# A GRU and a mixture of experts on one core: maxima by small matmuls, first tile at step 52, low halves by GpSimd

## The chip, the core and the metric

The kernel runs on one core of one Trainium2 chip. The metric is the device time of one launch in microseconds. The kernel before takes 1592.62 us, the median of 3 runs (1589.61 to 1595.33).

## What is computed

A GRU with 512 features runs over 256 time steps for 16 sequences. Each state (a token) then goes to its two best experts of eight, whose results are weighted and added to the input.

```python
def cell(h, x):
    gi = x @ W_ih + b_ih
    gh = h @ W_hh + b_hh
    i_r, i_z, i_n = jnp.split(gi, 3, axis=-1)
    h_r, h_z, h_n = jnp.split(gh, 3, axis=-1)
    r = jax.nn.sigmoid(i_r + h_r)
    z = jax.nn.sigmoid(i_z + h_z)
    n = jnp.tanh(i_n + r * h_n)
    h_new = (1.0 - z) * n + z * h
    return (h_new, h_new)
...
topk_s, topk_i = jax.lax.top_k(scores, TOP_K)          # TOP_K = 2, E = 8, H = 352
...
for e in range(E):
    h = jax.nn.silu(jnp.einsum('btd,hd->bth', x, W1[e])) * jnp.einsum('btd,hd->bth', x, W2[e])
    y = y + w[..., e:e + 1] * jnp.einsum('bth,dh->btd', h, W3[e])
x = x + y
```

## The kernel before, in words

**Two halves.** Every float32 matrix is scaled by a power of two and held as two float16 halves: a high one (scaled and rounded) and a low one (what rounding lost). A product is three matmuls of halves. The scale comes from a magnitude: ScalarE sums absolute values over each partition (`x_magnitude`, `wi_magnitude`, `prep`), GpSimd takes the greatest of the 128 sums (`partition_all_reduce`, in `most_of_x` and in lines 582, 593, 610, 618), VectorE makes the scale (`powers`). ScalarE then writes the high half (a scaled copy, lines 663, 675, 705) and VectorE the low half (raw x scale - high, one operation, lines 871, 883, 922).

**The recurrence.** Step t is `recur(t)` on TensorE: 96 small matmuls into `gr_ps`, `gn_bank`, `gz_ps`. Then VectorE and ScalarE take turns (`gru_step`, `gru_acts`): reduction `rpre`, sigmoid `rs`, product `rh`, `npre`, tanh, `nmh`, `znh`, and the new state as halves `hlog` and as `h_now`. Of VectorE's ten operations three read PSUM (line 939) and seven read two SBUF operands. Each engine's queue is in order and written out by hand: what stands behind a step's GRU work on an engine (a pass over expert weights, for one) stands ahead of the next step's.

**Beside it.** Every 4 steps TensorE projects 64 further tokens in two batches ("G", `project`, in the third and fourth step of four). Every 8 steps a group of 128 tokens is turned, scored and ranked ("R1", "R2"), GpSimd appends the tokens to the experts' lists in HBM (`append`) and finds which list pages have become full (`grow`, some 18 small operations). x comes in units of 128 tokens: SP loads it (`load_x`), ScalarE takes its magnitude at step 0 of 8, VectorE its scale at step 3, the halves follow at 4 and 5.

**Expert weights** are made in the first steps, `MAG_AT[e]` being the step at which expert e's three sums begin; high halves follow four steps later, low halves one step after those. The raw weights lie where the halves of later experts will go (`RAW_SLOT`), so some loads wait for the halves of an earlier expert (`RAW_AFTER`).

**Tiles.** A tile is a page of 128 tokens of one expert; there are 71. From step `FIRST` = 48 on one starts every 4 steps: transposes of x ("X"), two up products ("A", "B"), transposes of the hidden rows ("T"), the down product in two parts ("D0", "D1"), and an add into the output by GpSimd (`add_rows`). TensorE reads the tile's expert from SBUF into a register (`expert_of`), ahead of "X". 52 tiles fit beside the recurrence; 19 follow in the tail, where `tail` fixes TensorE's order and the last lines of each engine's program theirs. A tile's tokens are gathered by GpSimd (`gather`), which needs the tile's page from the list.

## Time and profile before

| | |
|---|---|
| median of 3 runs | 1592.62 us |
| profiled execution | 1591.52 us |
| its span | 1589.8 us |
| busy: TensorE | 1402.0 us (88%) |
| VectorE | 1043.1 us (66%) |
| ScalarE | 892.0 us (56%) |
| GpSimd | 436.5 us (27%) |

The profile has the engines as PE (TensorE matmuls), PEld (its weight loads), DVE (VectorE), ACT (ScalarE), POOL (GpSimd) and SP (which issues loads). L922 is line 922 of the kernel. An arrow at the end of a row, `[0.73 <-PE gr_ps L1146]`, tells for how long the engine was idle ahead of the row and what ended that; "issue" is idle time in which it waited for nothing that the profile shows. PEclk is the granted share of TensorE's clock.

### The profile page before, as it was taken

The numbers are of one execution on the slowest core, as the hardware profiler recorded it, in microseconds if no ns is written. First come the engines' busy times: TensorE is split into PE (matmuls) and PEld (weight loads), VectorE is DVE, ScalarE is ACT, GpSimd is POOL, SyncE is SP. The second block draws the span as 40 slices with busy tenths as digits, with TensorE's granted clock in tenths as the row PEclk, the third lists the DMA queues.
The fourth block names the chain that finished last, engine by engine and source line by source line (L and its number), as shares of the span: only waits on it lengthen the run. The fifth ranks groups of instructions, "written<-read, shape, count | busy, mean of one in ns | idle before, by whom it ended". The sixth has DMA issues, their size and how long they took to land.

```text
span 1589.8 us, 88409 instructions
## 1 busy us (share of the span) xinstructions
PE 1402.0 (88%) x37708; PEld 1225.1 (77%) x37708; DVE 1043.1 (66%) x4081; ACT 892.0 (56%) x2319; POOL 436.5 (27%) x895
## 2 busy tenths in 40 slices
PE   0675675789999999999999999999999999995998
PEld 0675675787888888888888888888888888883664
DVE  3776675576766777767767666777777777763342
ACT  3576564555555556555555555555555555653564
POOL 1001211222332222233323232333232223335443
PEclk9976776789999999999999999999999999998999
DMA  6434341201221222222222212222122222212431
GB/s 235 111 124 117 71 124 44 96 24 30 44 44 30 44 44 44 44 39 42 44 44 44 36 37 38 44 44 44 32 43 44 44 44 44 37 38 48 68 48 16
DMA packets 94977, 88.62 MB, mean 56 GB/s; under 512 B 41343, under 2 KB 74111, under 8 KB 94464
## 3 DMA queue, kind: packets, MB, share of 16 engines
q0 software_dynamic: 17952, 33.64, 12.3%
q1 hardware_dynamic: 76640, 49.32, 11.3%
q8 instruction: 305, 5.00, 1.4%
q14 instruction: 80, 0.66, 0.2%
HBM read 59.12 MB, written 35.72 MB: 60 GB/s over the span
## 4 chain that ended last, share of the span: by engine, by line
PE 80%; issue 7%; DVE 7%; ACT 2%; POOL 2%; DMA 1%; SPq 0%; DVEq 0%; POOLq 0%; ACTq 0%
PE gn_bank L1155 11%; PE gz_ps L1155 11%; PE gi_ps L1173 9%; PE y_ps L1244 9%; PE b_ps L1207 8%; PE a_ps L1207 8%; PE b_ps L1173 8%; PE gr_ps L1146 6%; PE gr_ps L1140 6%; PE tr_ps L1222 2%; PE tr_ps L1232 1%; DVE wexp L922 1%; PE tr_ps L1264 1%; DVE gi L892 1%; DMA wih<-h_tok,mt 1%
## 5 line engine op out<-in xcount | busy, mean ns | idle before, releaser
L1155 PE MATMUL gz_ps<-hlog,whh 128*128 128x32 f16 x8192 | 247.2, 178 | 8.6 <-issue 6.5
L1155 PE MATMUL gn_bank<-hlog,whh 128*128 128x32 f16 x8192 | 246.4, 178 | 3.2 <-issue 3.0
L1155 PEld LDWEIGHTS gz_ps<-hlog,whh 128*128 128x128 f16 x8192 | 225.2, 97 | 9.4 <-issue 6.9
L1155 PEld LDWEIGHTS gn_bank<-hlog,whh 128*128 128x128 f16 x8192 | 225.2, 96 | 3.7 <-issue 3.6
L1140 PE MATMUL gr_ps<-hlog,whh 128*128 128x16 f16 x4096 | 141.6, 170 | 74.5 <-DVE hlog L963 73.1
L1140 PEld LDWEIGHTS gr_ps<-hlog,whh 128*128 128x128 f16 x4096 | 130.9, 97 | 96.7 <-DVE hlog L963 76.9
L1173 PE MATMUL gi_ps<-xs,wih 128*128 128x64 f16 x4608 | 157.8, 198 | 51.0 <-DVE wih L883 45.1
L1173 PEld LDWEIGHTS gi_ps<-xs,wih 128*128 128x128 f16 x4608 | 150.1, 101 | 52.3 <-issue 49.7
L721 ACT ACTIVATE rs<-rpre,sc 128x64 f32<-128x64 f32 x256 | 88.2, 345 | 151.9 <-DVE rpre L939 150.4
L1244 PE MATMUL y_ps<-wexp,work 128*128 x639 | 159.8, 383 | 1.9 <-ACT work L756 1.9
L1173 PE MATMUL b_ps<-xs,wih 128*128 128x64 f16 x4608 | 150.9, 195 | 10.0 <-issue 7.4
L1173 PEld LDWEIGHTS b_ps<-xs,wih 128*128 128x128 f16 x4608 | 143.8, 99 | 11.1 <-issue 10.8
L535 POOL DMA_INDIRECT out_y<-work,mt x61 | 107.2, 1758 | 143.0 <-ACT work L780 88.1
L1146 PE MATMUL gr_ps<-hlog,whh 128*128 128x32 f16 x4096 | 143.0, 178 | 3.5 <-issue 3.5
L939 DVE TENSOR_REDUCE rpre<-gr_ps 128x64 f32<-128x128 f32 x256 | 74.3, 290 | 81.2 <-PE gr_ps L1146 71.9
L546 POOL DMA_INDIRECT meta<-meta_sb,pos_i x64 | 68.5, 1070 | 212.6 <-DVE base_e L1003 202.9
L1146 PEld LDWEIGHTS gr_ps<-hlog,whh 128*128 128x128 f16 x4096 | 121.8, 96 | 3.9 <-issue 3.9
L1207 PE MATMUL a_ps<-wexp,xgt 128*128 x744 | 122.0, 313 | 1.9 <-issue 1.7
L1207 PE MATMUL b_ps<-wexp,xgt 128*128 x744 | 121.1, 312 | 0.0
L939 DVE TENSOR_REDUCE hn<-gn_bank 128x64 f32<-128x128 f32 x256 | 73.5, 287 | 70.4 <-PE gn_bank L1155 70.3
L750 ACT ACTIVATE hid<-work,hscale 128x352 f16<-128x352 f32 x71 | 41.8, 588 | 137.3 <-DVE hscale L1025 137.3
L764 ACT COPY xgt<-tr_ps 128x1024 f16<-128x1024 f16 x53 | 53.6, 1012 | 104.5 <-PE tr_ps L1222 104.4
(191 smaller groups left out, 2546.3 us busy)
## 6 DMA issues: line engine op xcount, KB each, us to landing
wexp<-in_w_units SPq DMA_DIRECT2D x46, 256.0 KB, 4.1
x_raw<-in_x_feat SPq DMA_DIRECT2D x32, 256.0 KB, 4.5
h_tok<-xrow SPq DMA_DIRECT2D x32, 256.0 KB, 2.2
wexp<-in_w_hh SPq DMA_DIRECT2D x4, 768.0 KB, 6.8
wexp<-in_w_inproj SPq DMA_DIRECT2D x4, 768.0 KB, 11.8
wexp<-in_w_units SPq DMA_DIRECT2D x15, 192.0 KB, 4.7
mt<-meta SPq DMA_DIRECT2D x71, 1.0 KB, 2.5
tsc<-etab SPq DMA_DIRECT2D x71, 2.0 KB, 3.2
```

Source lines behind the costliest of these rows:

```text
L535: pool.indirect_dma_start(out=out, out_offset=bass.IndirectOffsetOnAxis(ap=mt[:, j % RING, 0:1].bitcast(I32), axis=0), in_=ysc[y_slot(j)], ...
L546: pool.indirect_dma_start(out=meta, out_offset=bass.IndirectOffsetOnAxis(ap=pos_i[:, i:i + 1], axis=0), in_=meta_sb[:, g, i], in_offset=No ...
L721: S.activation(rs[:], rpre[:], ACT.Sigmoid, scale=scale(SC_INV)).then_inc(sig_r, 1)
L750: S.activation(hid16[:, 0, 0:HE], hid[:], ACT.Copy, scale=hscale[:, 0:1]).then_inc(hid_hi, 1)
L764: S.copy(dst, tr_ps[:]).then_inc(tr_taken, 1)
L939: op(V.tensor_reduce(dst, gh[:].rearrange("p k a b -> p k b a"), AX_X, ALU.add))
L1140: pe.matmul(gr_ps[:, j, 0], whh[:, 1, k, j * P:(j + 1) * P], h[:, k, 0], start=False, stop=False, skip_group_check=True)
L1146: mm = pe.matmul(gr_ps[:, j], whh[:, 0, k, j * P:(j + 1) * P], h[:, k], start=False, stop=True, skip_group_check=True)
L1155: mm = pe.matmul(dst[:, j], whh[:, i, k, m * P:(m + 1) * P], h[:, k], start=False, stop=True, skip_group_check=True)
L1173: mm = pe.matmul(BATCH_BANKS[q][:, m * BTOK:(m + 1) * BTOK], wih[:, p, w_part, (b * K + k) * P:(b * K + k + 1) * P], xs[:, x_part, k, at:a ...
L1207: mm = pe.matmul(dst, xT[x_slot(j)][:, a * K + k], part[:, k], start=(i == 0 and k == 0), stop=(i == 2 and k == K - 1))
L1244: mm = pe.matmul(y_ps[:], hidT[:, PARTS[i][0] * HB + b], parts[PARTS[i][1]][:, b], start=((i, b) == DOWN[0]), stop=((i, b) == DOWN[-1]))
```

## The change

Four things change, and a schedule with them. (1) From x unit 1 on and for the experts, the greatest sum is found without GpSimd: VectorE masks the exponents, TensorE turns them into a row, VectorE takes the largest, TensorE spreads it over the partitions. In the setup GpSimd's all-reduces stay, but behind its ordinary work. (2) The low halves of expert weights move from VectorE to GpSimd, which makes them in two operations, the first in place. (3) `expert_of` stands behind the first part of the down product, and in the tail the order of X, D, R2, the gathers and the lists changes. (4) The first tile starts at step 52. Sums of expert e are taken at steps 5e to 5e+2, high halves five steps later, low halves one step after those. The magnitude of x is taken two steps earlier, one step after its load.

```diff
-    FIRST = 48
+    FIRST = 52
...
-    MAG_AT = (0, 4, 8, 13, 17, 23, 27, 37)
+    MAG_AT = tuple((5 * e, 5 * e + 1, 5 * e + 2) for e in range(7)) + ((41, 42, 38),)
+    HIGH_AT = tuple((5 * e + 5, 5 * e + 6, 5 * e + 7) for e in range(7)) + ((45, 47, 49),)
...
-    SPLIT_STEP = (1,) * 7 + (2,)
-    OUT_AT = (10, 18, 29, 38)
+    OUT_AT = (12, 22, 32, 42)
...
     def blocks(t):
-        work = batch_at(t)
+        work = [("P1", e) for e in range(E) if t == max(MAG_AT[e]) + 1]
+        work += [("P2", e) for e in range(E) if t == max(MAG_AT[e]) + 2]
+        if t // GS + 1 < UNITS_X and t % GS < 2:
+            work += [("X1" if t % GS == 0 else "X2", t // GS + 1)]
+        work += batch_at(t)
...
+        if t >= FIRST - 3 and s == 1:
+            work += [("E", j + 1)]
...
         if j + 1 < TILES:
-            tail += [("X", j + 1)]
+            tail += [("E", j + 1), ("X", j + 1)]
+        if j == MAIN_TILES:
+            tail += [("R2", LAST)]
...
# SP
+            def load_raw(t):
+                for e, before in RAW_AFTER.items():
+                    for w in range(3):
+                        if e < E - 1 and t == HIGH_AT[before][w] + 2:
+                            sp.wait_ge(prep_lo, 3 * before + w + 1)
+                            load_units(e, w)
+                        elif e == E - 1 and w < 2 and t == HIGH_AT[before][2] + 2:
+                            sp.wait_ge(prep_lo, 3 * (before + 1))
+                            load_units(e, w)
...
-            store_rows(LAST)
             for j in range(MAIN_TILES + 2, TILES):
+                if stage(j) == LAST and stage(j - 1) < LAST:
+                    store_rows(LAST)
                 take_up(j)
...
# GpSimd
-            most_of_x(0)
-            pool.wait_ge(mags_summed, 1)
-            G.partition_all_reduce(mags[:, 7:10], mags[:, 4:7], P, RMAX).then_inc(max_ready, 1)
             chain(G.memset(filler[:], 0.0))
...
+            pool.wait_ge(x_mag, 1)
+            G.partition_all_reduce(x_max_sb[:], x_sum[:], P, RMAX).then_inc(x_max, 1)
+            pool.wait_ge(mags_summed, 1)
+            G.partition_all_reduce(mags[:, 7:10], mags[:, 4:7], P, RMAX).then_inc(max_ready, 1)
...
+                    if t - 1 in HIGH_AT[e]:
+                        i = HIGH_AT[e].index(t - 1)
+                        w = ORDER[e][i]
+                        pool.wait_ge(prep_hi, 3 * e + i + 1)
+                        raw = raw_in(e, w)
+                        chain(G.tensor_scalar(raw, raw, prep_sc[:, w:w + 1], None, ALU.mult))
+                        G.tensor_tensor(split_out(e, w, 1), raw, split_out(e, w, 0), ALU.subtract
+                                        ).then_inc(prep_lo, 1)
-                if t % GS == 1 and t // GS + 1 < UNITS_X:
-                    most_of_x(t // GS + 1)
...
             gather(MAIN_TILES + 2)
+            add_rows(MAIN_TILES - 1)
+            gather(MAIN_TILES + 3)
             append(LAST)
             grow(LAST)
             grow(GROUPS)
-            add_rows(MAIN_TILES - 1)
...
# ScalarE
-                if t % GS == 0 and t // GS + 1 < UNITS_X:
-                    x_magnitude(t // GS + 1)
+                if t % GS == 6 and t // GS + 2 < UNITS_X:
+                    x_magnitude(t // GS + 2)
...
# VectorE
+            def exponents(bits, exp, sums):
+                chain(V.tensor_scalar(bits, sums.bitcast(I32), 0x7F800000, None, ALU.bitwise_and))
+                return V.tensor_scalar(exp, bits, 2.0 ** -23, 87.0, ALU.mult, ALU.max)
+            def largest(top, diag, turned, n):
+                chain(V.tensor_reduce(top[0:n], turned, AX_X, ALU.max))
+                return V.tensor_scalar(diag[0:n, 0:n], ident[0:n, 0:n], top[0:n, 0:1], None, ALU.mult)
...
             def prep(t):
-                    if s == 3:
-                        dve.wait_ge(prep_max, e + 1)
+                    s = t - max(MAG_AT[e])
+                    if s == 0:
+                        dve.wait_ge(prep_mag, 3 * (e + 1))
+                        exponents(prep_bits[:], prep_exp[:], prep_sum[:]).then_inc(prep_measured, 1)
+                    elif s == 1:
+                        dve.wait_ge(prep_turned, e + 1)
+                        largest(prep_top, prep_diag, TURNED, 3).then_inc(prep_topped, 1)
+                    elif s == 2:
+                        dve.wait_ge(prep_spread, e + 1)
                         if e:
                             dve.wait_ge(prep_hi, 3 * e)
+                            dve.wait_ge(prep_lo, 3 * e)
+                        scales(prep_pw[:], prep_sc[:], SPREAD)
...
-                        V.scalar_tensor_tensor(out=split_out(e, w, 1), in0=raw_in(e, w), scalar=prep_sc[:, w:w + 1],
-                                               in1=split_out(e, w, 0), op0=ALU.mult, op1=ALU.subtract
-                                               ).then_inc(prep_lo, 1)
...
# TensorE
             def turn_x(j):
-                expert_of(j)
...
+            def turn_exponents(e):
+                pe.wait_ge(prep_measured, e + 1)
+                if e:
+                    pe.wait_ge(prep_scale, e)
+                pe.matmul(TURNED, prep_exp[:], ident[:], start=True, stop=True).then_inc(prep_turned, 1)
+            def spread_exponents(e):
+                pe.wait_ge(prep_topped, e + 1)
+                pe.matmul(SPREAD, ones[0:3, :], prep_diag[0:3, :], start=True, stop=True).then_inc(prep_spread, 1)
```

## Rows read from the trace of the kernel before

**Rows 1.** Stretches: from:to, length, busy us of PE, PEld, DVE, ACT, POOL; PEclk, DMA

```profile
57.20:339.80 282.60, 193.26 (x6443) 188.68 (x6440) 190.38 (x698) 166.47 (x394) 41.66 (x116) 0.73 0.28 82
...
360.10:1436.30 1076.20, 1051.57 (x29476) 928.74 (x29474) 755.06 (x3086) 611.78 (x1721) 319.37 (x670) 1.00 0.21 41
1436.30:1589.80 153.50, 128.09 (x986) 80.24 (x982) 52.28 (x160) 79.22 (x143) 62.13 (x76) 0.95 0.29 46
```

**Rows 2.** Waits in 57 to 340: who waited for whom, us in total, times, longest

```profile
PE gr_ps L1140 <- DVE hlog L963: 72.2, 31, 12.9
...
DVE prep_max_sb L901 <- POOL prep_max_sb L618: 16.2, 2, 11.8
...
DVE rh L949 <- ACT rs L721: 10.3, 34, 1.0
```

**Rows 3.** Timeline of the setup: start, us, engine, line, what [idle before]

```profile
24.40 1.82 DVE L1081 SCALAR_TENSOR_TENSOR whh<-wexp,sc,whh 128x1536 f16<-128x1536 f32 x1
...
36.66 0.72 POOL L610 PARTITION_ALL_REDUCE wi_max_sb<-wi_sum  x2 [7.02 <-issue]
37.14 0.15 DVE L901 TENSOR_SCALAR wi_max_sb<-wi_max_sb 128x1 f32<-128x1 f32 x1 [10.93 <-POOL wi_max_sb L610]
...
49.85 3.55 DVE L883 SCALAR_TENSOR_TENSOR wih<-wexp,wi_sc,wih 128x1536 f16<-128x1536 f32 x2
```

**Rows 4.** Groups of instructions in 57 to 340 (busy us, mean ns)

```profile
L922 DVE SCALAR_TENSOR_TENSOR wexp<-wexp,prep_sc 128x1408 f16<-128x1408 f32 x16 | 26.9, 1678 | 0.1
```

**Rows 5.** Timeline of step 9 (its first reduction starts at 102.17)

```profile
102.60 1.36 ACT L689 ACTIVATE xgt<-wexp 128x1408 f16<-128x1408 f32 x1
...
103.96 0.33 ACT L721 ACTIVATE rs<-rpre,sc 128x64 f32<-128x64 f32 x1
...
104.58 0.28 DVE L951 SCALAR_TENSOR_TENSOR npre<-rh,sc,gi 128x64 f32<-128x64 f32 x1
...
106.23 0.23 DVE L965 TENSOR_TENSOR hlog<-h_now,hlog 128x64 f16<-128x64 f32 x1
106.38 1.68 DVE L922 SCALAR_TENSOR_TENSOR wexp<-wexp,prep_sc 128x1408 f16<-128x1408 f32 x1
106.57 0.59 PE L1146 MATMUL gr_ps<-hlog,whh 128*128 128x32 f16 x16
...
107.97 0.28 DVE L939 TENSOR_REDUCE rpre<-gr_ps 128x64 f32<-128x128 f32 x1
```

**Rows 6.** Groups of GpSimd in the whole span, by shape

```profile
L564 POOL TENSOR_TENSOR scan<-scan 128x8 f32<-128x8 f32 x99 | 20.9, 211 | 7.8
...
L566 POOL TENSOR_TENSOR ahead<-row_no,tiles 128x1 f32<-128x1 f32 x33 | 6.5, 196 | 2.6
...
L594 POOL MEMSET wexp<- 128x514 f32 x1 | 0.6, 595 | 0.0
```

**Rows 7.** Timelines: GpSimd and VectorE at the same time, three places

```profile
188.25 1.68 DVE L922 SCALAR_TENSOR_TENSOR wexp<-wexp,prep_sc 128x1408 f16<-128x1408 f32 x1
...
189.10 0.89 POOL L556 TENSOR_TENSOR fill<-fill,count 128x8 f32<-128x8 f32 x1 [9.77 <-issue]
...
1057.20 0.31 DVE L949 TENSOR_TENSOR rh<-rs,hn 128x64 f32<-128x64 f32 x1
1057.24 0.19 POOL L556 TENSOR_TENSOR fill<-fill,count 128x8 f32<-128x8 f32 x1 [8.04 <-issue]
...
1174.93 0.98 POOL L546 DMA_INDIRECT meta<-meta_sb,pos_i  x1 [0.30 <-issue]
1175.02 0.23 DVE L960 TENSOR_TENSOR znh<-zs,nmh 128x64 f32<-128x64 f32 x1
```

**Rows 8.** Timeline: transposes of x in a tile beside the recurrence

```profile
1166.17 0.61 PE L1222 MATMUL tr_ps<-ident,xgt 128*128 128x128 f16 x8 [0.23 <-issue]
```

**Rows 9.** Timeline of the tail: the transposes behind its longest hole

```profile
1469.67 1.03 PE L1222 MATMUL gn_bank<-ident,wih 128*128 128x128 f16 x8 [12.14 <-DMA wih<-h_tok,mt]
```

**Rows 10.** The page's DMA issues: x count, KB each, median us to landing

```profile
x_raw<-in_x_feat SPq DMA_DIRECT2D x32, 256.0 KB, 4.5
```

More of the change, by code:

```diff
@@ L110, in gru_moe_kernel @@
             tail += [("B", j)]
-        if j == MAIN_TILES:
-            tail += [("R2", LAST)]
         if j - 1 < TILES:
@@ L306, in gru_moe_kernel @@
         wi_loaded = [sem(f"wi_loaded_{p}") for p in range(WI)]
-        raw_loaded = [sem(f"raw_loaded_{e}") for e in range(E)]
+        raw_loaded = [[sem(f"raw_loaded_{e}_{w}") for w in range(3)] for e in range(E)]
         filled = sem("filled")
@@ L322, in gru_moe_kernel @@
         x_max = sem("x_max")
+        x_measured = sem("x_measured")
+        x_turned = sem("x_turned")
+        x_topped = sem("x_topped")
+        x_spread = sem("x_spread")
         x_scaled = sem("x_scaled")
@@ L397, in wi_raw @@
             return spare[:, 2 * SLOT + p * n:2 * SLOT + (p + 1) * n]
-        RAW_DMAS = [16 * (2 * (((e + 1) * HE - 1) // P - e * HE // P + 1) + HB) for e in range(E)]
+        RAW_DMAS = [[16 * n for n in (u, u, HB)] for u in
+                    (((e + 1) * HE - 1) // P - e * HE // P + 1 for e in range(E))]
+        TURNED = y_ps[0:3, 0:P]
+        SPREAD = y_ps[:, P:P + 3]
+        X_TURNED = gi_ps[0:1, BATCH * BTOK:BATCH * BTOK + P]
+        X_SPREAD = gi_ps[:, 0:1]
         N_BIAS, N_CONSTS, N_SETUP = 2, 21, 64
@@ L429, in load_units @@
                                  rows[e * HE + b * P:e * HE + b * P + n]).then_inc(got, 16)
-            def load_raw(e):
-                if e in RAW_AFTER:
-                    sp.wait_ge(prep_lo, 3 * (RAW_AFTER[e] + 1))
-                for w in range(3):
-                    load_units(e, w)
+            def load_raw(t):
[7 more added lines that the diff above has]
+                            load_units(e, w)
+                        elif e == E - 1 and w == 2 and t == MAG_AT[before][2] + 1:
+                            sp.wait_ge(prep_mag, 3 * (before + 1))
+                            load_units(e, w)
             def tile_of(j):
@@ L476, in _ @@
             for e in range(3):
-                load_raw(e)
+                for w in range(3):
+                    load_units(e, w)
             sp.wait_ge(filled, 1)
@@ L481, in _ @@
             for t in range(T):
-                for e, before in RAW_AFTER.items():
-                    if t == MAG_AT[before] + 8:
-                        load_raw(e)
+                if t % GS == 6 and t // GS + 2 < UNITS_X:
+                    load_x(t // GS + 2)
+                load_raw(t)
                 if t in OUT_AT:
@@ L800, in _ @@
             wi_high(WI - 1)
+            x_magnitude(1)
             act.wait_ge(setup, N_SETUP)
@@ L827, in _ @@
                     take_x(j + 1)
-                if t % GS == 0 and t // GS + 1 < UNITS_X:
-                    x_magnitude(t // GS + 1)
+                if t % GS == 6 and t // GS + 2 < UNITS_X:
+                    x_magnitude(t // GS + 2)
                 if t % GS == 4 and t // GS + 1 < UNITS_X:
@@ L1118, in _ @@
                         x_low(t // GS + 1)
+                    elif t % GS == 7 and t // GS + 2 < UNITS_X:
+                        x_measure(t // GS + 2)
             choose(LAST)
@@ L1165, in project @@
                     pe.wait_ge(ffn_ops, ffn(B_BEFORE_BATCH[n] - 1, "HID"))
+                if n >= 2 and not q and (i + 1) // 2 < UNITS_X:
+                    pe.wait_ge(x_scaled, (i + 1) // 2 + 1)
                 at = i % 2 * BTOK
@@ L1277, in ranks, with turn_x_exponent, spread_x_exponent @@
                           ).then_inc(rank_mm, 1)
+            def turn_exponents(e):
[6 more added lines that the diff above has]
+                pe.matmul(SPREAD, ones[0:3, :], prep_diag[0:3, :], start=True, stop=True).then_inc(prep_spread, 1)
+            def turn_x_exponent(u):
+                pe.wait_ge(x_measured, u)
+                pe.wait_ge(gi_taken, 8 * u - 6)
+                pe.matmul(X_TURNED, x_exp[:], ident[:], start=True, stop=True).then_inc(x_turned, 1)
+            def spread_x_exponent(u):
+                pe.wait_ge(x_topped, u)
+                pe.matmul(X_SPREAD, ones[0:1, :], x_diag[0:1, :], start=True, stop=True).then_inc(x_spread, 1)
             def run(work):
                 kind, n = work[0], work[1]
-                if kind == "A":
+                if kind == "P1":
+                    turn_exponents(n)
+                elif kind == "P2":
+                    spread_exponents(n)
+                elif kind == "X1":
+                    turn_x_exponent(n)
+                elif kind == "X2":
+                    spread_x_exponent(n)
+                elif kind == "E":
+                    expert_of(n)
+                elif kind == "A":
                     up(n, 0)
```

92 lines of the change are left out of this document (53 added, 39 removed).

## The prediction

> **What bounds the kernel now.** I read the page's slices first, then one table of stretches, then the waits and the timeline of each stretch. The reader should see four stages. The setup ends at 57.2 us with the first step of the recurrence; steps 0 to 47, without tiles, take 282.6; steps 48 to 51, with the first tile, 360.1 - 339.8 = 20.3; steps 52 to 255 take 1076.2; the tail, 153.5 [rows 1]. In the third stage TensorE is busy 1051.6 of 1076.2 us, so whatever is saved there on another engine is worth nothing. In steps 0 to 47 TensorE is busy 193.3 of 282.6, and its granted clock averages 0.73, between its levels of 1.2 and 2.4 GHz. There the recurrence bounds: TensorE waits 72.2 us for the new state from VectorE [rows 2]. That stage is the one which the change rebuilds. The profiled execution took 1591.52 us, 1.1 under the median of the three runs, so the same difference is put on the median.
>
> **Setup.** GpSimd stands idle for some 7 us whenever it goes from ordinary work to partition_all_reduce or back: 7.02 before the maxima of the input weights, with nothing to wait for [rows 3]. VectorE loses 10.93 us behind it. The change puts all ordinary work first and the all-reduces together behind it. VectorE's own queue from 24.40 on is then four low halves of whh, four scale groups and four low halves of wih: 4 x 1.82 + 4 x 0.78 + 4 x 1.82 = 17.7 us (0.78: four small operations of 0.15 to 0.21 and their waits), so it ends at 42.1 instead of 53.4 [rows 3]. ScalarE's passes of 1.5 us fit between, as does its new x pass, since the seeds wait for VectorE. I take -11; bounds -13 and -6 (if one more reload stands between).
>
> **Low halves leave VectorE.** 24 operations, 1.68 us each for 1408 columns [rows 4]. In step 9 one ran from 106.38, TensorE had finished the matmuls of the next gate at 107.16, and the next step's first reduction started at 107.97 instead: 0.8 us lost of 1.68 [rows 5]. Where the low half starts later the loss nears the whole operation, but the chain after a late start is half a microsecond shorter, as its other operands lie ready. I take 1.1 each: -26; bounds -19 (0.8) and -40 (all of it).
>
> **Maxima by matmul.** VectorE waited 16.2 us in two places for an all-reduce that stood behind the reload and the list work of GpSimd [rows 2]: -16. In place of it come two matmuls of one row each and two or three VectorE operations of 0.15 to 0.2 us, eight times for experts and 31 times for x. The matmuls stand behind a whole step of matmuls and wait for results a step old, so they cost their issue alone, under 0.1 us a pair. But the exponents are taken in the step of the third sum: VectorE, in order, waits for ScalarE's last pass and then makes two operations before the next step's first reduction. That is some 0.9 us, eight times: +7 (0 to +12).
>
> **ScalarE's passes coincide.** High halves of expert e and sums of expert e+1 now share their three steps each time. Step 9 shows what that costs: the sum pass of 1.36 us at 102.60 put the sigmoid at 103.96, 1.5 us behind its input [rows 5]. In steps with a projection half of that hides. 24 x 0.75 = 18, less the 10.3 that VectorE already waits for that sigmoid [rows 2]: +8 (0 to +26).
>
> **Moved loads and waits.** x_magnitude now follows its load by one step, on ScalarE ahead of the next sigmoid; low halves of expert 6 release the load of expert 7 two steps ahead of its use, and SP's queue waits there with x behind it. On SP x now goes ahead of the raw loads and output copies of its own step, and the store of the last rows behind two tile look-ups; neither has a waiter near. Each can hold ScalarE for a few us, some six times at most: +6 (0 to +16). Steps 48 to 51 lose their tile: -1. One tile more goes to the tail.
>
> **Low halves on GpSimd.** This decides. The trace has no large GpSimd operation that reads SBUF, so its length is bounded: two-operand operations average 211 ns for 8 columns and 196 for one, 2.1 ns a column, which gives 3.2 us for 1408; a memset of 514 takes 0.595, which would give 1.6 [rows 6]. For the first operation (one operand, in place) I take the memset's slope, 1.6 us; for the second 3.2, its rows being the nearer. GpSimd has the time: 24 x 4.9 = 118 us in some 280. Does VectorE run on beside it? The trace says that the two do not share. A GpSimd sum of 8 columns, 0.19 us when alone, took 0.89 inside VectorE's low half and ended with it; and where GpSimd's came 40 ns behind a two-operand operation of the recurrence, that one took 0.31 instead of 0.23 [rows 7]. 0.08 us is far more than 16 reads would take by turns, so I read it as a hold for the whole access. If a 3.2 us operation holds likewise, every VectorE operation of the chain with two SBUF operands (seven of ten a step) waits for its end. Played through step 9: the high half is ready at 102.7, the first GpSimd operation hides behind ScalarE's pass until 104.4, the second starts about 104.6, and the operation that ran at 104.58 waits until 107.8. That is 3.2 us lost. Between the last such operation of a step (its end at 106.46) and the first of the next (107.16 + 0.28 + 0.35 and the gaps between) lie some 1.4 us, and of a hold that covers them whole 1.8 is lost, and 1.5 if TensorE's work covers a little more [rows 5]. I take 2.5: 24 x 2.5 = +60; bounds +36 and +77, and 0 if nothing is held.
>
> The Trainium skill, "SBUF — State Buffer", section "Who interferes with whom", states this rule: a VectorE instruction with two SBUF inputs and a GpSimd instruction that reads SBUF exclude each other, and whichever starts first keeps the shared read interface for its whole instruction. By it the price is near my upper bound, 77, and the time near 1636. "GPSIMD Engine Reference", section "Elementwise — side-by-side cycle accounting", gives 4497 ns for a two-input add of 2048 columns; an estimate by that page is 3.1 us for 1408, against the 3.2 worked out from rows.
>
> **Steps 52 to 255.** 204 steps in both kernels. Tile numbers read earlier save at most the 0.23 us that TensorE idles before the transposes of x [rows 8], seen about once in two tiles: -5. The x pass of 0.84 us now delays one sigmoid in eight steps, and VectorE makes three more small operations; the projection on TensorE covers most: +5. Net 0 (-8 to +10).
>
> **Tail.** One tile more, but the tail has a hole of 12.14 us, where TensorE waits for a gather that GpSimd issues behind the last list [rows 9]. After the change one more gather stands ahead of that list, so the extra tile fills the hole; the list itself starts later, behind the add of an earlier tile. Net 0 (-6 to +4).
>
> **Sum.** -11 - 26 - 16 + 7 + 8 + 6 - 1 + 60 + 0 + 0 = +27. 1591.5 + 27 = 1618.5; on the median 1619.
>
> **Rivals.**
> (1) No hold: GpSimd's reads slip between VectorE's. Then the 60 go, and about 6 come back where GpSimd's list work (every eighth step) makes VectorE wait for the last low half: 1619 - 60 + 6 = 1565, faster. For it: inside a GpSimd DMA issue of 0.98 us an operation of the recurrence kept its 0.23 [rows 7]. Against it: the same group's other rows, where GpSimd's operands are columns of SBUF. It decides from a price of 1.4 us a matrix, (60 - 27) / 24, below which the change wins.
> (2) Short hold: GpSimd takes two operands at the memset's slope, 1.6 us, so about 1.0 a matrix is lost: 1619 - 36 = 1583. Against it: the slope of rows 6.
> (3) x lands late: if the load often misses the sigmoid's slack in steps 52 to 255, ScalarE holds the chain each eighth step, 25 times 1.4 us: 1654. Against it: x lands 4.5 us after its issue [rows 10], and ScalarE comes to it a step of 5.3 us (1076.2 / 204) and more later.
>
> **How the numbers follow.** Forecast 0.56, no hold 0.25, short hold 0.12, late x 0.07. The forecast's own range is 1600 to 1640: the hold's bounds give 1595 and 1636, the other terms widen it a little. To leave out no more than 2 in 10 the range must reach into rival 1: 1562 to 1640. About 0.3% (4.8 us) can be told from no change. Faster: 0.25 + 0.07 (most of rival 2) = 0.32. Same: 0.05 of rival 2 and 0.04 of the forecast's edge = 0.09. Slower: 0.59.
>
> **What would show it.** First reduction of step 0 at 46 us (setup). GpSimd groups of 1.6 and 3.2 us, 24 each. In steps with a low half, two-operand VectorE operations that start late or last up to 3 us and end with GpSimd's; a step of some 7.5 us there against 5 otherwise. VectorE's waits for GpSimd's maxima gone, waits for sums of about 1 us in their place. Step 52 some 38 us later after step 0 than now. A hole of about half the size in the tail. I am wrong if VectorE's operations keep 0.23 to 0.28 us inside the long GpSimd operations.

## The result and the profile after

The changed kernel takes 1642.13 us, the median of 10 runs (1636.12 to 1647.55), against 1590.06 before, also of 10: a ratio of 1.033, 95% interval 1.0305 to 1.0355. It is slower, as forecast, by 52 us where 27 were forecast: 1619 was named, with 1640 as the end of the range. Its profiled execution has a span of 1637.1 us against 1589.8. It is read below against the trace of before, 47.3 us apart. One of the four runs of the kernel e1 below, 1643.2 us at a granted clock of 0.82 where its others had 0.95, is in its median but not in its ratio.

The same stretches as in [rows 1]: steps 0 to 51, steps 52 to 255 (up to the first reduction of step 255), and the tail with the rest of that step (from:to, length, busy us of PE, PEld, DVE, ACT, POOL; PEclk, DMA).

```profile
50.58:410.60 360.02, 224.97 (x7020) 217.21 (x7017) 269.26 (x776) 175.57 (x421) 199.09 (x155) 0.69 0.22 66
410.60:1480.17 1069.57, 1054.29 (x29569) 930.31 (x29566) 768.26 (x3159) 612.84 (x1721) 300.84 (x646) 1.00 0.21 41
1480.17:1637.00 156.83, 136.96 (x1031) 85.15 (x1027) 54.89 (x166) 82.95 (x150) 65.01 (x78) 0.95 0.31 49
```

Step 0 starts 6.6 earlier, at 50.6 instead of 57.2. Steps 0 to 51 take 57.1 longer than the 302.9 of before (282.6 + 20.3), steps 52 to 255 take 6.6 less, the tail 3.3 more. The whole loss is in the stage that the change rebuilds; VectorE is busy 269 us there although it has lost 24 operations of 1.7 us.

GpSimd's two operations, by shape, in steps 0 to 51 (busy us, mean ns | idle before):

```profile
L647 POOL TENSOR_SCALAR wexp<-wexp,prep_sc 128x1408 f32<-128x1408 f32 x16 | 61.5, 3842 | 89.5 <-ACT wexp L737 89.5
L648 POOL TENSOR_TENSOR wexp<-wexp 128x1408 f16<-128x1408 f32 x16 | 45.7, 2855 | 1.3
```

The first takes 3.84 us where the forecast, by the slope of [rows 6], had 1.6; the second 2.86 where it had 3.2. The two together are 6.7 us, not 4.9. Now a step that meets them. Timeline of step 6, which lasts 11.4 us from one first reduction (L1000, `rpre`) to the next:

```profile
77.74 0.29 DVE L1000 TENSOR_REDUCE rpre<-gr_ps 128x64 f32<-128x128 f32 x1
77.76 3.86 POOL L647 TENSOR_SCALAR wexp<-wexp,prep_sc 128x1408 f32<-128x1408 f32 x1 [40.38 <-ACT wexp L737]
...
79.28 1.75 DVE L1010 TENSOR_TENSOR rh<-rs,hn 128x64 f32<-128x64 f32 x1 [0.39 <-ACT rs L753]
...
81.67 2.96 DVE L1017 SCALAR_TENSOR_TENSOR nmh<-nt,sc,h_now 128x64 f32<-128x64 f32 x1
81.70 2.85 POOL L648 TENSOR_TENSOR wexp<-wexp 128x1408 f16<-128x1408 f32 x1
...
84.54 3.84 POOL L647 TENSOR_SCALAR wexp<-wexp,prep_sc 128x1408 f32<-128x1408 f32 x1
85.11 2.68 DVE L1021 TENSOR_TENSOR znh<-zs,nmh 128x64 f32<-128x64 f32 x1 [0.47 <-DVE nmh L1017]
...
88.10 0.60 PE L1206 MATMUL gr_ps<-hlog,whh 128*128 128x16 f16 x16 [5.96 <-DVE hlog L1024]
...
88.46 2.86 POOL L648 TENSOR_TENSOR wexp<-wexp 128x1408 f16<-128x1408 f32 x1
89.18 0.29 DVE L1000 TENSOR_REDUCE rpre<-gr_ps 128x64 f32<-128x128 f32 x1
```

Three operations of the chain, 0.23 to 0.29 us when alone, last 1.75, 2.96 and 2.68; the one beside GpSimd's second operation ends with it, those beside the first 0.6 us ahead of its end. The low halves of two matrices come back to back, since their high halves are one step apart, so that the hold goes on through the whole step. It also takes operations with one operand, the small ones of the new maxima:

```profile
93.87 4.16 POOL L647 TENSOR_SCALAR wexp<-wexp,prep_sc 128x1536 f32<-128x1536 f32 x1 [2.55 <-ACT wexp L737]
...
95.28 2.77 DVE L896 TENSOR_SCALAR prep_bits<-prep_sum 128x3 int32<-128x3 int32 x1
...
98.11 3.09 POOL L648 TENSOR_TENSOR wexp<-wexp 128x1536 f16<-128x1536 f32 x1
98.16 0.15 DVE L896 TENSOR_SCALAR x_bits<-x_sum 128x1 int32<-128x1 int32 x1
```

`prep_bits` (three columns) is held to the end of the pass (95.28 + 2.77 = 98.05, 93.87 + 4.16 = 98.03); `x_bits`, one column, slips through in 0.15. Waits in 50 to 410 (who for whom: us in total, times, longest), against [rows 2]:

```profile
PE gr_ps L1206 <- DVE hlog L1024: 104.9, 38, 8.1
...
ACT nt L760 <- DVE npre L1012: 37.0, 37, 5.3
...
PE y_ps L1350 <- DVE prep_exp L897: 16.3, 6, 6.6
...
DVE prep_bits L896 <- ACT xgt L721: 12.4, 6, 3.4
DVE rh L1010 <- ACT rs L753: 11.7, 22, 3.0
```

VectorE's 16.2 us of waiting for GpSimd's maxima are gone, TensorE's wait for the new state is up from 72.2 to 104.9, and its small matmul waits 16.3 for exponents that are held themselves.

### The profile page after: what moved, and what is told of

Read it like the earlier page. It is cut to its first block, busy times and chain, and to the rows that moved or that the text cites. A ratio compares the mean times of both kernels' runs of the same rounds, so it can differ in the third digit from the quotient of the medians.

```text
span 1637.1 us, 88583 instructions
## 1 busy us (share of the span) xinstructions
PE 1425.8 (87%) x37786; PEld 1241.7 (76%) x37786; DVE 1122.5 (69%) x4174; ACT 894.7 (55%) x2319; POOL 574.5 (35%) x904
## 4 chain that ended last, share of the span: by engine, by line
PE 77%; DVE 12%; issue 4%; ACT 3%; POOL 2%; DMA 2%; DVEq 0%; POOLq 0%; ACTq 0%
PE gn_bank L1221 11%; PE gz_ps L1221 10%; PE y_ps L1311 8%; PE gi_ps L1241 8%; PE a_ps L1275 8%; PE b_ps L1241 8%; PE b_ps L1275 7%; PE gr_ps L1212 6%; PE gr_ps L1206 6%; DVE rh L1010 2%; DVE nmh L1017 2%; DVE znh L1021 1%; PE tr_ps L1289 1%; PE tr_ps L1299 1%; DMA x_raw<-in_x_feat 1%
## 5 line engine op out<-in xcount | busy, mean ns | idle before, releaser
L568 POOL DMA_INDIRECT out_y<-work,mt x61 | 99.0, 1622 | 515.3 <-ACT work L812 401.5
L1241 PE MATMUL gi_ps<-xs,wih 128*128 128x64 f16 x4608 | 164.0, 200 | 46.3 <-DVE wih L944 37.9
L1241 PEld LDWEIGHTS gi_ps<-xs,wih 128*128 128x128 f16 x4608 | 155.3, 103 | 49.5 <-issue 46.7
L1241 PE MATMUL b_ps<-xs,wih 128*128 128x64 f16 x4608 | 154.4, 197 | 8.9 <-issue 6.3
L1241 PEld LDWEIGHTS b_ps<-xs,wih 128*128 128x128 f16 x4608 | 147.2, 100 | 9.9 <-issue 9.6
L579 POOL DMA_INDIRECT meta<-meta_sb,pos_i x64 | 64.6, 1010 | 188.4 <-DVE base_e L1064 178.3
L647 POOL TENSOR_SCALAR wexp<-wexp,prep_sc 128x1408 f32<-128x1408 f32 (+1 forms) x23 | 90.6, 3939 | 102.0 <-ACT wexp L737 102.0
L1000 DVE TENSOR_REDUCE hn<-gn_bank 128x64 f32<-128x128 f32 x256 | 74.2, 290 | 71.8 <-PE gn_bank L1221 71.3
L1010 DVE TENSOR_TENSOR rh<-rs,hn 128x64 f32<-128x64 f32 x256 | 84.1, 328 | 51.8 <-ACT rs L753 33.5
L1017 DVE SCALAR_TENSOR_TENSOR nmh<-nt,sc,h_now 128x64 f32<-128x64 f32 x256 | 96.8, 378 | 30.1 <-ACT nt L760 0.2
```

The costliest lines, as they stand in the source:

```text
L568: pool.indirect_dma_start(out=out, out_offset=bass.IndirectOffsetOnAxis(ap=mt[:, j % RING, 0:1].bitcast(I32), axis=0), in_=ysc[y_slot(j)], ...
L647: chain(G.tensor_scalar(raw, raw, prep_sc[:, w:w + 1], None, ALU.mult))
L1000: op(V.tensor_reduce(dst, gh[:].rearrange("p k a b -> p k b a"), AX_X, ALU.add))
L1010: op(V.tensor_tensor(rh[:], rs[:], hn[:], ALU.mult))
L1017: op(V.scalar_tensor_tensor(out=nmh[:], in0=nt[:], scalar=scale(SC_H), in1=h_now[:, now], op0=ALU.mult, op1=ALU.subtract))
L1241: mm = pe.matmul(BATCH_BANKS[q][:, m * BTOK:(m + 1) * BTOK], wih[:, p, w_part, (b * K + k) * P:(b * K + k + 1) * P], xs[:, x_part, k, at:a ...
```

## The experiments

All are made from the changed kernel or from e1. Steps 0 to 51 are measured from the first reduction of step 0 to that of step 52, as above. Ratios are to the kernel before, run beside them on the same chip; where kernels were not run side by side, their times are compared by these ratios. The lengths of the stages come from one profiled execution each. The programs of e1, e9 and e10 are the same up to step 48, and their steps 0 to 51 took 285.3, 289.4 and 286.9, so that differences of some 4 us there say nothing.

| kernel | us, median | ratio, 95% | steps 0-51 | 52-255 | tail |
|---|---|---|---|---|---|
| before | 1590.1 | | 302.9 | 1076.2 | 153.5 |
| changed | 1642.1 | 1.033 (1.0305 to 1.0355) | 360.0 | 1069.6 | 156.8 |
| e1 low halves on VectorE | 1567.9 | 0.9875 (0.9845 to 0.9905) | 285.3 | 1066.6 | 157.8 |
| e2 memsets of like length | 1585.3 | 0.9978 (0.9961 to 0.9994) | 307.2 | 1071.2 | 159.2 |
| e3 without the scaling | 1575.6 | 0.9918 (0.9887 to 0.995) | 297.0 | 1070.7 | 156.9 |
| e4 in pieces | 1651.8 | 1.0401 (1.038 to 1.0422) | 377.8 | 1070.6 | 156.7 |
| e5 one memset | 1566.1 | 0.9864 (0.9835 to 0.9893) | 286.6 | 1070.6 | 156.7 |
| e6 scaled by a tensor | 1625.7 | 1.0237 (1.0182 to 1.0293) | 345.0 | 1071.7 | 157.9 |
| e7 scaling alone | 1587.6 | 0.9994 (0.9973 to 1.0015) | 308.5 | 1072.7 | 157.0 |
| e8 pieces, own scales | 1630.1 | 1.0277 (1.0243 to 1.0312) | 351.5 | 1069.4 | 157.8 |
| e9 lists first | 1570.1 | 0.984 (0.9815 to 0.9865) | 289.4 | 1079.1 | 151.4 |
| e10 number ahead of x | 1593.5 | 0.9998 (0.9979 to 1.0017) | 286.9 | 1097.3 | 157.4 |
| e11 sums at the old steps | 1576.5 | 0.9901 (0.9871 to 0.9931) | 293.3 | 1071.4 | 157.6 |
| e12 low halves made twice | 1606.8 | 1.0089 (1.006 to 1.0119) | 321.1 | 1076.8 | 159.6 |

**e1, the low halves back on VectorE.**

```diff
 # GpSimd
-                    if t - 1 in HIGH_AT[e]:
...
-                        chain(G.tensor_scalar(raw, raw, prep_sc[:, w:w + 1], None, ALU.mult))
-                        G.tensor_tensor(split_out(e, w, 1), raw, split_out(e, w, 0), ALU.subtract
-                                        ).then_inc(prep_lo, 1)
 # VectorE, at the end of prep(t)
+                    if t - 1 in HIGH_AT[e]:
...
+                        V.scalar_tensor_tensor(out=split_out(e, w, 1), in0=raw_in(e, w), scalar=prep_sc[:, w:w + 1],
+                                               in1=split_out(e, w, 0), op0=ALU.mult, op1=ALU.subtract
+                                               ).then_inc(prep_lo, 1)
```

> The changed kernel with the low halves back on VectorE, one operation each; all else as changed. Steps 0 to 51 grew by 57 us. Theory A (the hold, larger than forecast): if my other terms of that stage are right (-26 - 16 + 7 + 8 + 6 - 1 = -22), the hold costs 57 + 22 = 79, and this kernel takes 1642 - 79 + 26 = 1589, with no VectorE operation over 2 us. Rival B (hold as forecast, 60; the coinciding passes, third sums and loads cost 19 more than forecast): 1642 - 60 + 26 = 1608. Rival C (all 98.6 us by which VectorE operations are stretched in that stage lie on the path): 1642 - 99 + 26 = 1569.

It takes 1567.9 us, faster than both kernels. The move to GpSimd alone costs 360.0 - 285.3 = 74.7 us of steps 0 to 51, and everything else that the change does gains there: 302.9 - 285.3 = 17.6. That is the time of rival C, but two of its terms are off, as e5 shows: of the 98.6 us some 73 lie on the path, and the low halves bring back nothing where it took 26. Steps 0 to 51 of e1 by the stretch, its low halves and three of VectorE's waits:

```profile
49.68:335.00 285.32, 216.85 (x7015) 209.05 (x7012) 209.39 (x799) 175.06 (x422) 39.60 (x107) 0.75 0.28 83
```

```profile
L981 DVE SCALAR_TENSOR_TENSOR wexp<-wexp,prep_sc 128x1408 f16<-128x1408 f32 (+1 forms) x23 | 39.5, 1719 | 0.1
```

```profile
DVE rh L1008 <- ACT rs L744: 15.0, 35, 2.3
...
DVE hn L998 <- PE gn_bank L1219: 9.3, 20, 0.6
...
DVE prep_bits L887 <- ACT xgt L712: 4.4, 5, 1.8
```

**e5, nobody computes the low halves.**

```diff
-                        chain(G.tensor_scalar(raw, raw, prep_sc[:, w:w + 1], None, ALU.mult))
-                        G.tensor_tensor(split_out(e, w, 1), raw, split_out(e, w, 0), ALU.subtract
-                                        ).then_inc(prep_lo, 1)
+                        G.memset(split_out(e, w, 1), 0.0).then_inc(prep_lo, 1)
```

> The changed kernel with one GpSimd memset of the low half in place of its two operations: the low halves of the expert weights are left out, and neither VectorE nor GpSimd computes them. It is the floor against which a low half is priced. Theory A (my term: an operation of 1.68 us on VectorE costs 1.1): the kernel with the low halves on VectorE took 1567.9, so 1568 - 26 = 1542. Rival B (on VectorE they lie almost wholly beside TensorE's work, at 0.3 each or less): 1560 or more, and then most of the gain that I gave to their leaving was never there.

It takes 286.6 for steps 0 to 51, no less than e1 with its 41 us of low halves on VectorE, and 1566.1 in all, a ratio 0.0011 below that of e1 (some 2 us) with intervals of 0.003 on either side: rival B. So these operations cost almost nothing on VectorE in the changed kernel. VectorE's waits in e5 tell where their time goes:

```profile
DVE hn L997 <- PE gn_bank L1218: 21.8, 34, 4.9
...
DVE prep_bits L893 <- ACT xgt L718: 13.3, 7, 2.8
...
DVE prep_pw L901 <- POOL wexp L646: 5.2, 1, 5.2
```

VectorE, set free, waits for ScalarE's third sum 13.3 us instead of 4.4, and for TensorE (`hn`) 21.8 instead of 9.3; once, 5.2 us, for the memset of an earlier expert. Without that wait the floor would be some 281, and against the three executions named above (285.3 to 289.4) the low halves cost between nothing and 8 us in all, not 26. No run leaves them out of the kernel before, so what they cost in its schedule stays open.

**e12, the low halves made twice on VectorE.**

```diff
-                        V.scalar_tensor_tensor(out=split_out(e, w, 1), in0=raw_in(e, w), scalar=prep_sc[:, w:w + 1],
...
+                        def low():
+                            return V.scalar_tensor_tensor(out=split_out(e, w, 1), in0=raw_in(e, w),
...
+                        chain(low())
+                        low().then_inc(prep_lo, 1)
```

> The kernel with the low halves on VectorE, each made twice: 24 further operations of 1.68 to 1.81 us, 41 us in all. Against the kernel without any (1566) the first 41 us cost about 2. Theory A (VectorE has slack in these steps, as the next step waits for ScalarE's passes and TensorE, and some of it is left): 1568 + 24 x 0.3 to 0.8 = 1575 to 1587. Rival B (the slack is used up by the first, so that the second costs its length and its wait): 1568 + 24 x 1.8 = 1611. Rival C (still hidden): 1568 to 1572.

Steps 0 to 51 grow by 321.1 - 285.3 = 35.8 us, 1.5 for each second operation, near rival B (1606.8 for 1611). The first copy lies in time that VectorE has free; the second has none left. A row in which such an operation delays the next step by 0.8 [rows 5] was no measure of what its absence would give.

**e2, operations of like length that only write.** The low halves are left out.

```diff
-                        chain(G.tensor_scalar(raw, raw, prep_sc[:, w:w + 1], None, ALU.mult))
-                        G.tensor_tensor(split_out(e, w, 1), raw, split_out(e, w, 0), ALU.subtract
-                                        ).then_inc(prep_lo, 1)
+                        for _ in range(4):
+                            chain(G.memset(raw, 0.0))
+                        G.memset(split_out(e, w, 1), 0.0).then_inc(prep_lo, 1)
```

> The changed kernel with GpSimd's two operations replaced by five memsets of the same places, which read nothing: the low halves of the expert weights are left out. GpSimd's time per matrix should stay near 6.7 us (four memsets of some 1.5 and one more). Theory A (GpSimd's reads hold the port): VectorE's two-operand operations keep 0.22 to 0.29 us inside the memsets and the kernel takes about 1642 - 79 = 1563. Rival B (any long GpSimd operation on SBUF holds VectorE, or what waits for GpSimd's end is what costs): about 1642, unchanged.

GpSimd is as busy as in the changed kernel (189.7 against 199.1 us in steps 0 to 51), and the stage takes 307.2, between e5 and the changed kernel; the 1585.3 in all lie between theory A (1563) and rival B (1642). Timeline of e2 in two places:

```profile
91.03 4.25 POOL L648 MEMSET wexp<- 128x1536 f32 x3
91.37 0.28 DVE L1017 SCALAR_TENSOR_TENSOR nmh<-nt,sc,h_now 128x64 f32<-128x64 f32 x1
91.76 0.23 DVE L1021 TENSOR_TENSOR znh<-zs,nmh 128x64 f32<-128x64 f32 x1
...
351.96 1.38 POOL L649 MEMSET wexp<- 128x1536 f16 x1
351.96 1.40 DVE L1041 TENSOR_SCALAR hot<-iota_e,top_f 128x8 f32<-128x8 f32 x1
```

Inside a memset the two-operand operations of the chain keep 0.23 and 0.28; over the stage `znh` averages 225 ns and `nmh` 286, as in e1 (226 and 286), against 600 and 745 in the changed kernel. So it is GpSimd's reading that holds the chain, as theory A had it. A one-operand operation of eight columns waits for the memset's end all the same. That and a wait of VectorE for GpSimd's last low half (15.6 us in two places) are what the trace shows for the 307.2 - 286.6 = 20.6 us that are left; how they share them was not tried. The Trainium skill, "SBUF — State Buffer", section "Who interferes with whom", says that a VectorE instruction with two SBUF inputs contends with a GpSimd instruction that reads SBUF and not with one that only writes, and that casts and tensor_scalar can contend with GpSimd when they run in a mode that takes both ports. The trace agrees with the first by its 0.23 and 0.28. The 1.40 is one of the operations that the second names; in which mode it ran the trace does not show.

**e3 and e7, one of the two operations alone.** e3 leaves the scaling out, e7 the subtraction.

```diff
 # e3
-                        chain(G.tensor_scalar(raw, raw, prep_sc[:, w:w + 1], None, ALU.mult))
...
 # e7
+                        G.tensor_scalar(split_out(e, w, 1), raw_in(e, w), prep_sc[:, w:w + 1], None, ALU.mult
+                                        ).then_inc(prep_lo, 1)
```

> The changed kernel without GpSimd's first operation (the scaling in place), so that the low halves are wrong; the subtraction of 2.85 us stays. It tells what the first operation, 3.84 us where I had 1.6, costs. Theory A (each operation holds for its own length, so the loss of 79 us is split about as their lengths): 79 x 3.84 / 6.69 = 45 us less, about 1597. Rival B (the first operation hides behind ScalarE's pass and the second carries the loss, as the forecast played it through): 1630 to 1642.

> The changed kernel with GpSimd's first operation alone, written straight into the low half (the subtraction is left out, the low halves are wrong). The kernel with the subtraction alone (2.85 us) took 1575.6, that with both 1642.1. Theory A (one operation of 3 to 4 us fits mostly between the two-operand operations of one step and the next, two in a row don't, so it is the sum of both that costs): the scaling alone stays near the subtraction alone, 1578 to 1592. Rival B (the scaling costs what it took off when it was left out, 63 us, wherever it stands): about 1543 + 63 = 1606, with 1543 as an estimated floor (1568 less 25).

Over the floor of e5 (286.6) the subtraction alone costs 297.0 - 286.6 = 10.4, the scaling alone 308.5 - 286.6 = 21.9, and both together 360.0 - 286.6 = 73.4: more than twice the sum. One operation of 3 to 4 us a matrix lies for the most part where VectorE has nothing of two operands to do; two in a row do not fit. The chain shows it: in e3 `rh` alone is stretched (556 ns on average against 226 in e1), in e7 `rh` (639) and a little `znh` (282), in the changed kernel `nmh` and `znh` as well. Neither theory of e3 had this: it took 1575.6, less than either said. Theory A of e7 was made from it and held (1587.6 for 1578 to 1592).

**e6, the scaling as a product of two operands.**

```diff
-                        chain(G.tensor_scalar(raw, raw, prep_sc[:, w:w + 1], None, ALU.mult))
+                        chain(G.tensor_tensor(raw, raw, prep_sc[:, w:w + 1].to_broadcast([P, raw.shape[1]]), ALU.mult))
```

> The changed kernel with GpSimd's first operation, the scaling in place, as a product of two operands (raw times the scale broadcast along the row). The two-operand subtraction takes 2.85 us per 1408 columns, so this one should take about 2.9 instead of 3.84. Leaving the first operation out took 62.9 us off steps 0 to 51, 0.68 per us of its time. Theory A (what counts is how long GpSimd reads): 24 x 0.94 x 0.68 = 15 less than 1642, about 1627. Rival B (the one-operand form itself is what costs): well under that, 1600 or less. Rival C (only the number of operations counts): 1642.

Groups of e6 in 50 to 410:

```profile
L647 POOL TENSOR_TENSOR wexp<-wexp,prep_sc 128x1408 f32<-128x1408 f32 (+1 forms) x23 | 59.8, 2598 | 112.1 <-ACT wexp L737 112.1
```

The same scaling takes 2.60 us as a product of two tensors, 3.94 as a product with a scalar per partition (x23, both lengths). The stage shrinks by 15.0, the time to 1625.7, near theory A (1627): a shorter read costs less. The operation came out shorter than the 2.9 that theory A took, and the ratio is known to 0.0055 only (9 us), so that the agreement to 1 us is luck.

**e4 and e8, the operations in eight pieces.**

```diff
+                        for c in range(8):
+                            at = slice(c * n, (c + 1) * n)
+                            chain(G.tensor_scalar(raw[:, at], raw[:, at], prep_sc[:, w:w + 1], None, ALU.mult))
+                        for c in range(8):
...
+                            ins = G.tensor_tensor(low[:, at], raw[:, at], high[:, at], ALU.subtract)
 # e8 also: prep_sc with three columns for each expert, and
-                            dve.wait_ge(prep_lo, 3 * e)
```

> The changed kernel with each of GpSimd's two operations cut into eight of 176 (192) columns. Theory A (whichever starts first keeps the port for its whole instruction): no VectorE operation is held longer than one piece, about 0.55 us; some 12 two-operand operations meet GpSimd's work per matrix and lose half a piece, 0.25, each: 24 x 12 x 0.25 = 72, with 1563 as the floor 1635, and 1611 if only 8 meet it. Rival B (the two engines share by turns, so that the loss goes by columns): VectorE operations still last up to 3 us, and the time stays at 1642 or a little above for the 14 further starts per matrix.

> The kernel with GpSimd's operations in eight pieces, with scales of its own for each expert, so that VectorE's next scales don't wait for GpSimd's last low half (that wait was 72.5 us in six places, up to 19.0). Theory A (in pieces the hold is gone, and that wait alone made the kernel slow): 1652 - 72 = 1580. Rival B (GpSimd is the bound: 24 matrices at about 11 us are 264 of 378 us, and the lateness goes on to the loads that wait for the low halves and from there to ScalarE's sums): 1625 to 1652, with ScalarE waiting for raw weights.

GpSimd's groups in e4 and VectorE's longest wait there:

```profile
L651 POOL TENSOR_SCALAR wexp<-wexp,prep_sc 128x176 f32<-128x176 f32 (+1 forms) x182 | 135.7, 745 | 83.3 <-ACT wexp L743 68.4
L654 POOL TENSOR_TENSOR wexp<-wexp 128x176 f16<-128x176 f32 (+1 forms) x176 | 86.9, 529 | 1.8
```

```profile
DVE prep_pw L910 <- POOL wexp L654: 72.5, 6, 19.0
```

The long hold is gone: `rh`, `nmh` and `znh` average 254, 343 and 264 ns in e4 against 725, 745 and 600 in the changed kernel, which speaks for a lock that lasts one instruction, theory A of e4. Its time (1635 at most) missed all the same, and the 1651.8 fit rival B, whose long operations are not there. A piece of the scaling takes 0.745 us, where an eighth of 3.84 is 0.48. A matrix so takes GpSimd 8 x (0.745 + 0.529) = 10.2 us and the starts between them, and GpSimd falls behind: the next expert's scale, which may not overwrite the last one before it is read, waits 72.5 us. With scales of its own for each expert (e8, where ScalarE too waits for earlier low halves only from expert 5 on) that wait goes and 1651.8 becomes 1630.1; ScalarE now waits instead, for x and for raw weights whose loads stand behind GpSimd's low halves:

```profile
ACT xrow L694 <- DMA x_raw<-in_x_feat: 40.3, 4, 23.7
ACT xgt L727 <- DMA wexp<-in_w_units: 38.9, 5, 19.6
ACT wexp L744 <- POOL wexp L654: 19.2, 3, 7.5
```

So rival B of e8 held (1630.1 for 1625 to 1652): GpSimd has not the time for 24 matrices in small pieces.

**e10, the tile number ahead of the transposes of x again** (on e1).

```diff
-        if t >= FIRST - 3 and s == 1:
-            work += [("E", j + 1)]
...
             def turn_x(j):
+                expert_of(j)
```

> The kernel with the low halves on VectorE, and the tile number read ahead of the transposes of x again, as before the change. In the kernel before, TensorE idles 9.1 us in all ahead of these transposes in steps 52 to 255 (51 tiles), in the changed one 0.1. Theory A (the read stands open there, and all of it is on the path, as TensorE bounds): steps 52 to 255 take 9 longer, 1568 + 9 = 1577, and the tail some 2 more. Rival B (as in the forecast, half of it): 1573. Rival C (nothing, the gain of that stage comes from elsewhere): 1568.

By the ratios it costs 0.9998 - 0.9875 = 1.2%, 20 us (14 to 25), where theory A, the dearest, had 9 and some 2 in the tail. TensorE's wait in steps 52 to 255 of e10:

```profile
PE tr_ps L1286 <- issue: 19.8, 28, 1.0
```

In the kernel before the same view has 5.4 us in 18 places, and the changed kernel has no such row. So the read shows more idle time beside the new work of this stage than it had shown before. Why it grew was not tried.

**e11, the sums at the steps of the kernel before** (on e1).

```diff
-    MAG_AT = tuple((5 * e, 5 * e + 1, 5 * e + 2) for e in range(7)) + ((41, 42, 38),)
+    BEGIN = (0, 4, 8, 13, 17, 23, 27)
+    MAG_AT = tuple((b, b + 1, b + 2) for b in BEGIN) + ((37, 38, 39),)
...
```

> The kernel with the low halves on VectorE, and the experts' sums at the steps of the kernel before (0, 4, 8, 13, 17, 23, 27 and 37), high halves five steps later, so that sums and high halves share a step less often. It tells what the new schedule costs. Theory A (my terms: coinciding passes 8): 1568 - 8 = 1560. Rival B (they are hidden and the schedule costs nothing): 1565 to 1571. Rival C (sums four steps apart put more sums into steps with a third sum and a low half): 1572 or more.

The ratio is 0.0026 above that of e1, with intervals of 0.003 on either side: no gain from pulling the passes apart, so theory A fell and the new schedule costs nothing against the old steps. Whether the old steps are dearer (rival C, 1572 or more, with 1576.5 measured) these intervals do not settle.

**e9, the lists ahead of the add in the tail** (on e1).

```diff
-            add_rows(MAIN_TILES - 1)
             gather(MAIN_TILES + 3)
             append(LAST)
             grow(LAST)
             grow(GROUPS)
+            add_rows(MAIN_TILES - 1)
```

> The kernel with the low halves on VectorE, and in the tail GpSimd's order as gather, lists, add instead of add, gather, lists. In that kernel the tail has two holes on TensorE, 3.62 and 5.52 us, both ended by the landing of a gather that GpSimd issues behind the add of an earlier tile (11.27 us of waiting for that tile's result). Theory A (the add's place makes the holes): both go, 1567.9 - 9.1 = 1559. Rival B (the list work itself, some 12 us, makes the second one): only the first goes, 1564. Rival C (the late add holds back a buffer of a later tile): 1568 or more.

The tail shrinks from 157.8 to 151.4. Its holes in e1, and then in e9:

```profile
1410.44 0.62 PE L1287 MATMUL gn_bank<-ident,wih 128*128 128x128 f16 x8 [1.14 <-DMA wih<-h_tok,mt]
1424.95 0.62 PE L1287 MATMUL gn_bank<-ident,wih 128*128 128x128 f16 x8 [3.62 <-DMA wih<-h_tok,mt]
1438.63 1.04 PE L1287 MATMUL gn_bank<-ident,xgt 128*128 128x128 f16 x8 [5.52 <-DMA xgt<-h_tok,mt]
```

```profile
1428.24 0.92 PE L1287 MATMUL gn_bank<-ident,wih 128*128 128x128 f16 x8 [2.51 <-DMA wih<-h_tok,mt]
...
1451.27 0.62 PE L1287 MATMUL gn_bank<-ident,xgt 128*128 128x128 f16 x8 [4.19 <-DMA xgt<-h_tok,mt]
```

Three holes of 10.28 us in all become two of 6.70: one of 4.19 stays, as the add now stands between the lists and the next gather. By the ratios e9 is 0.35% under e1, 5.6 us, near rival B (4 under) but no larger than its uncertainty; of the kernels here it is the fastest by ratio. (Its steps 52 to 255 took 1079.1 in the profiled execution, where the same program took 1066.6 in e1: of the 12.5 us between them, TensorE was idle for 7.2 and busy for 5.3.)

## Why the forecast was right in its direction and short by 20 us

By the spans the kernel lost 47.3 us where 27 were forecast, 20 more (by the medians 25). Every term or group of terms has now a measurement of its own, from the profiled executions.

| term | forecast | measured | from |
|---|---|---|---|
| setup | -11 (-13 to -6) | -6.6 | 57.2 and 50.6 |
| low halves leave VectorE | -26 (-40 to -19) | +1.3 | e5 - e1 |
| maxima, sums, passes, loads, steps 48 to 51 | -16 + 7 + 8 + 6 - 1 = +4 | -17.6 | e1 - before |
| hold of the port (all that GpSimd's two operations cost) | +60 (36 to 77) | +73.4 | changed - e5 |
| steps 52 to 255 | 0 | -6.6 | |
| tail | 0 | +3.3 | |
| sum | +27 | +47.2 | 47.3 between the spans |

**The step that failed** is "Low halves leave VectorE": "I take 1.1 each: -26; bounds -19 (0.8) and -40 (all of it)". What was seen in one step was priced 24 times. e5 and e12 show that the first such operation per step costs next to nothing and the second 1.5: without them VectorE waits for ScalarE's sum and for TensorE. With this term at zero the sum would have been +53 and the time 1646. That this is within 4 us of the one measured is luck, as the other misses, of up to 22 us, nearly cancel. The split holds for the changed kernel: had the low halves cost more in the schedule of before, their gain would stand in the third row of the table.

**The hold** was right in kind and 13 too small, within its bounds. Two parts of it: the first operation was sized 1.6 us by the memset's slope and took 3.84, and the step played through had one matrix whose first operation hides behind ScalarE's pass, while the trace has two matrices back to back, so that little hides (step 6). That one-operand operations of VectorE are held too was not foreseen; `prep_bits` alone has 1582 ns on average in the changed kernel and 167 in e1. Of the 73.4, 360.0 - 307.2 = 52.8 are there only when GpSimd reads (e2); the rest e2 has too, with memsets alone. Rivals 1 and 2 fall with the rows of step 6. The rule of the Trainium skill that the forecast names ("SBUF — State Buffer", "Who interferes with whom") put this term near 77, nearer to the 73.4 than the 60 chosen. Its "whole instruction" fits beside the subtraction; beside the scaling VectorE is let go 0.6 us ahead of the end, and of "whichever starts first" the rows of step 6 show an exception (`nmh`, 0.03 us ahead of the subtraction and held).

**The other terms of steps 0 to 51** were 22 too dear. The 16.2 us of waits went, as forecast. The third sums cost VectorE 4.4 us of waiting in e1 (+7 was taken), VectorE's wait for the sigmoid rose from 10.5 to 15.0, and ScalarE waited 16.0 us for x in five places, yet the stage gained 17.6: most of these waits must lie beside others. e11 shows it for the coinciding passes; for the rest it is not shown.

**The setup** gained 6.6 of 11. Timeline of the setup after:

```profile
17.86 0.38 POOL L633 PARTITION_ALL_REDUCE x_max_sb<-x_sum  x1 [10.13 <-issue]
18.34 0.15 DVE L962 TENSOR_SCALAR x_max_sb<-x_max_sb 128x1 f32<-128x1 f32 x1 [9.21 <-POOL x_max_sb L633]
...
28.07 1.82 DVE L1142 SCALAR_TENSOR_TENSOR whh<-wexp,sc,whh 128x1536 f16<-128x1536 f32 x1
...
42.63 3.55 DVE L944 SCALAR_TENSOR_TENSOR wih<-wexp,wi_sc,wih 128x1536 f16<-128x1536 f32 x2
```

"VectorE's own queue from 24.40 on" was the slip: the maximum of x stands behind the ordinary work now, GpSimd idles 10.13 us ahead of it, and the queue begins at 28.07. From there the 17.7 of the forecast hold: 28.07 + 17.7 = 45.8, and the last low half ends at 46.2.

**Steps 52 to 255** gained 6.6 where the read of the tile number and the new work were to cancel at 5 each. That is less than the 12.5 between two executions of one program (e9), and the net of about 0 was luck: the read is worth some 20 (e10), and e10 less before, 1097.3 - 1076.2 = 21.1 by one execution each, is what the new work took. Rival 3 fell: these steps are no slower.

**The tail** lost 3.3. With the extra tile TensorE has 8.9 us more to do there (136.96 against 128.09), and its waits for gathers shrink by only 6.1: 3.40, 0.70 and 12.14 [rows 9] before, 0.95 and these two after:

```profile
1503.41 0.62 PE L1289 MATMUL gn_bank<-ident,wih 128*128 128x128 f16 x8 [3.84 <-DMA wih<-h_tok,mt]
...
1516.96 1.03 PE L1289 MATMUL gn_bank<-ident,xgt 128*128 128x128 f16 x8 [5.39 <-DMA xgt<-h_tok,mt]
```

The larger is about half of the old one, as forecast. The other's gather stands behind the add, which the forecast had not counted (e9 moves it).

## What to carry to other kernels

Price a removed operation by what its engine would wait for next, not by the delay that one row shows: run the kernel with it left out, or twice, before trading anything for it. In this kernel a GpSimd operation of 2.9 us that read SBUF held VectorE's two-operand operations to its end, one of 3.8 us to 0.6 us ahead of it; one a matrix cost 10 or 22 us in all beside the recurrence, two in a row 73, and cutting them into pieces freed VectorE at the price of GpSimd's own time. Here the rest of the change is worth 1.25% of the kernel, and the low halves on GpSimd turned it into a loss of 3.3%.

## What the runs showed of the hardware that was not expected

- GpSimd multiplies 1408 float32 columns by a scalar per partition in 3.84 us, and as a product of two tensors, one of them broadcast, in less (2.60 on average over 1408 and 1536 columns, where the other averages 3.94); a subtraction with a float16 operand takes 2.86.
- During GpSimd's one-operand pass VectorE's two-operand operation is let go before the pass ends (79.28 + 1.75 = 81.03 against 77.76 + 3.86 = 81.62), during the two-operand pass only with its end (81.67 + 2.96 = 84.63 against 81.70 + 2.85 = 84.55). So it is for all 36 operations of the chain that are held in steps 0 to 51 of the changed kernel: 0.6 to 0.8 ahead of the end, or 0.08 behind it. Coming first does not save VectorE: this `nmh` starts 0.03 us ahead of GpSimd's subtraction and is held for the whole of it, as in seven other places.
- VectorE's one-operand operations of three and eight columns are held by GpSimd's reads and by its memsets; `x_bits`, of one column, is not (0.15 us inside a pass), unless it stands right behind one that is held (up to 1.22 us in e2).
- TensorE's read of a tile number costs 20 us (e10, by the ratios) in a place where TensorE waited 5.4 us in the kernel before.
